# Two expert layers around attention: no output copy, scatters that skip padding, waits and memsets on other engines

### What is the reference?

```python
def _L0_ffn_ref(hidden_states, gate_weight, up_weight, down_weight, topk_idx, topk_weight):
    ...
    perm = jnp.argsort(flat_expert)
    tok_sorted = jnp.repeat(jnp.arange(n), top_k)[perm]
    group_sizes = jnp.bincount(flat_expert, length=n_experts).astype(jnp.int32)
    xs = x[tok_sorted]
    g = jax.lax.ragged_dot(xs, jnp.swapaxes(gate_weight, 1, 2), group_sizes)
    u = jax.lax.ragged_dot(xs, jnp.swapaxes(up_weight, 1, 2), group_sizes)
    hmid = jax.nn.silu(g) * u
    o = jax.lax.ragged_dot(hmid, jnp.swapaxes(down_weight, 1, 2), group_sizes)
    o = o * flat_weight[perm][:, None]
    y = jnp.zeros((n, h), dtype=x.dtype).at[tok_sorted].add(o)
    return y.reshape(b, s, h)
...
x = x + 0.5 * _L0_ffn_ref(_layernorm(x, axis=-1), ...)
x = x + _L0_attn_ref(_layernorm(x, axis=-1), ...)
x = x + 0.5 * _L0_ffn_ref(_layernorm(x, axis=-1), ...)
```

### What was edited?

The second expert stage and the attention stage write to the output tensor itself, and `final` is gone. Row numbers of padding stay out of range, and the scatter takes the gather's bounds check; the 256 spare rows, their zeroing and four small VectorE steps in `route` go. The waits for the last transfers of a stage move from GpSimd to SyncE. The zeroing of the gather buffers moves from one memset on GpSimd to four on VectorE, and each of the first four gathers waits for its own.

```diff
--- before.py
+++ after.py
@@ -45,7 +45,6 @@
 FAR = 1 << 20
 KROWS = 3 * HD + 4
 XROW = D + E
-TX = T + 2 * P
 XB = 4
 OB = 4
 IB = 4 * XB
@@ -109,7 +108,6 @@
         tidx, tidxf = sb("tidx", [P, NT * K], I32), sb("tidxf", [P, NT * K])
         twk, wd, weq = sb("twk", [P, NT * K]), sb("wd", [P, NT, E]), sb("weq", [P, NT * K, E])
         twin, twins = sb("twin", [P, NT, K]), sb("twins", [P, NT, 2])
-        trash, zero = sb("trash", [P, 2]), sb("zero", [P, 2 * D])
         onehot, cum = sb("onehot", [P, E, J]), sb("cum", [P, E, J])
         cnt = sb("cnt", [P, E])
         small = sb("small", [P, 6, E])
@@ -130,7 +128,7 @@
         s_pos, s_eq, s_valp, s_valc = sem("pos"), sem("eq"), sem("valp"), sem("valc")
         s_mm, s_ln, s_spare, s_spare_g = sem("mm"), sem("ln"), tb["spare"]["v"], tb["spare"]["g"]
         s_stat, s_mom, s_rstd = sem("stat"), sem("mom"), sem("rstd")
-        s_tin, s_wd, s_weq, s_init, s_zero = sem("tin"), sem("wd"), sem("weq"), sem("init"), sem("zero")
+        s_tin, s_wd, s_weq, s_init = sem("tin"), sem("wd"), sem("weq"), sem("init")
         s_x = [sem(f"x{k}") for k in range(4)]
         s_o = [sem(f"o{k}") for k in range(4)]
         cst, cst_r = tb["cst"], sb("cst", [P, C_END - C_KEEP])
@@ -260,10 +258,6 @@
                 ch.step(v.tensor_scalar(pair_i[:, :], pair_i[:, :], 2, None, ALU.arith_shift_right))
                 ch.step(v.tensor_copy(pair[:, 0, :], pair_i[:, :]))
 
-                ends_of = pair[:, 0, :].rearrange("p (b two) -> p b two", two=2)
-                for h in range(2):
-                    ch.step(v.tensor_scalar(trash[:, h:h + 1], routing(C_COL, 1), float(T + h * P), None, ALU.add))
-                    ch.step(v.tensor_scalar(ends_of[:, :, h], ends_of[:, :, h], trash[:, h:h + 1], None, ALU.min))
                 ch.step(v.tensor_copy(tb["tok"][:, :], pair[:, 0, :]))
 
                 ch.step(v.tensor_tensor(ended[:, :, :], last[0:1, :].unsqueeze(1).to_broadcast([1, NB + 2, E]),
@@ -303,8 +297,6 @@
                 a.dma_start(twk[:, :], wk_d).then_inc(s_tin, 16)
                 a.dma_start(x1_d[0:T, :].rearrange("(p r) n -> p (r n)", p=P),
                             x_d.rearrange("(p r) n -> p (r n)", p=P)).then_inc(s_init, 16)
-                a.wait_ge(s_zero, 1)
-                a.dma_start(x1_d[T:TX, :].rearrange("(p r) n -> p (r n)", r=2), zero[:, :]).then_inc(s_init, 16)
                 a.wait_ge(s_wd, 5)
                 a.dma_start(xn_d[:, D:XROW].rearrange("(t p) e -> p t e", p=P), wd[:, :, :]).then_inc(s_init, 16)
                 with a.Fori(0, NCH // 2) as i:
@@ -314,13 +306,12 @@
                         a.wait_ge(s_eq, q + 1)
                         a.activation(val[:, h, :, 1, :], eqc[:, h, :, :], ACT.Identity,
                                      scale=routing(C_COL, 1)).then_inc(s_valp, 1)
-                a.wait_ge(s_init, 48)
+                a.wait_ge(s_init, 32)
 
             @block.gpsimd
             def _(g):
                 ch = Chain(g, s_wd)
                 part = weq[:, :, :].rearrange("p (t k) e -> p t k e", k=K)
-                g.memset(zero[:, :], 0.0).then_inc(s_zero, 1)
                 g.wait_ge(s_tin, 32)
                 ch.step(g.tensor_scalar(twk[:, :], twk[:, :], 0.5, None, ALU.mult))
                 g.wait_ge(s_weq, 1)
@@ -480,6 +471,8 @@
                 for b in range((NB - AHEAD - 1) // NS * NS, NB):
                     go(b, b % NS)
                     ahead(b, b % NS)
+                for n in range(OB):
+                    sp.wait_ge(s_sca[n], 16 * (NB // OB))
 
             @block.gpsimd
             def _(g):
@@ -489,7 +482,10 @@
 
                 def gather(b, n, fetched):
                     g.wait_ge(s_it, fetched)
-                    if not below(b, XB):
+                    if below(b, XB):
+                        g.sem_inc(s_spare, 1)
+                        g.wait_ge(s_zero, b + 1)
+                    else:
                         g.sem_inc(s_spare, 1)
                         g.wait_ge(s_xh, b - (XB - 1))
                     g.sem_inc(s_spare, 1)
@@ -502,14 +498,11 @@
                     g.wait_ge(s_go, b + 1)
                     g.sem_inc(s_spare, 1)
                     g.indirect_dma_start(x_d, bass.IndirectOffsetOnAxis(it[:, n:n + 1], 0), ob[:, n % OB, :], None,
-                                         compute_op=ALU.add).then_inc(s_sca[n % OB], 16)
+                                         bounds_check=tok_max, oob_is_err=False, compute_op=ALU.add).then_inc(s_sca[n % OB], 16)
 
                 tok_max = g.alloc_register(f"{name}_tok_max")
                 g.reg_mov(tok_max, T - 1)
 
-                g.memset(idle[:, 0:1], 0.0)
-                g.memset(xg[:, :, :], 0.0).then_inc(s_zero, 1)
-                g.wait_ge(s_zero, 1)
                 for b in range(IB):
                     if b % XB == 0:
                         fetched = indices(b, b, b // XB)
@@ -525,9 +518,6 @@
                         gather(b, n, fetched)
                 for b in range(NB - LAG, NB):
                     scatter(b, b % IB)
-
-                for n in range(OB):
-                    g.wait_ge(s_sca[n], 16 * (NB // OB))
 
             @block.tensor
             def _(pe):
@@ -751,6 +741,9 @@
                     if there(b + 1):
                         weights_low(b + 1, (r + 1) % NS, 3)
 
+                v.memset(idle[:, 0:1], 0.0)
+                for b in range(XB):
+                    v.memset(xg[:, b, :], 0.0).then_inc(s_zero, 1)
                 for b in range(2):
                     find_new(b, b)
                     for q in range((4, 2)[b]):
@@ -1037,6 +1030,9 @@
                 with sp.Fori(0, B - 1) as b:
                     batch(b)
                 batch(B - 1)
+                sp.wait_ge(s_x2o, 16 * B)
+                for r in range(RX):
+                    sp.wait_ge(s_n2o[r], stored(B, r))
 
             @block.gpsimd
             def _(g):
@@ -1104,9 +1100,6 @@
                 with g.Fori(0, B - 1) as b:
                     batch(b)
                 batch(B - 1)
-                g.wait_ge(s_x2o, 16 * B)
-                for r in range(RX):
-                    g.wait_ge(s_n2o[r], stored(B, r))
 
             @block.tensor
             def _(pe):
@@ -1487,18 +1480,6 @@
                     finish(B - 1, t)
 
 
-def final(nc, d, out_d):
-
-    with ExitStack() as c:
-        s_out = c.enter_context(nc.semaphore("z_out"))
-        with nc.Block() as block:
-            @block.sync
-            def _(sp):
-                sp.dma_start(out_d.rearrange("(p r) n -> p (r n)", p=P),
-                             d["x2"][0:T, :].rearrange("(p r) n -> p (r n)", p=P)).then_inc(s_out, 16)
-                sp.wait_ge(s_out, 16)
-
-
 def macaron(nc, x, idx, wk, w, wqkv, bqk, bvo, wout, const, bias, out):
     with ExitStack() as c:
         sb = lambda n, shape, dt=F32: c.enter_context(nc.sbuf_tensor(n, shape, dt))
@@ -1508,13 +1489,12 @@
         tb["spare"] = {e: c.enter_context(nc.semaphore(f"spare_{e}")) for e in "vags"}
         hbm = lambda n, shape: nc.dram_tensor(n, shape, F32, kind="Internal").ap()
         xn = hbm("xn_rows", (T, XROW))
-        x1, x2 = hbm("x1_rows", (TX, D)), hbm("x2_rows", (TX, D))
-        d = {"wqkv": wqkv, "bqk": bqk, "bvo": bvo, "wout": wout, "bias": bias, "x1": x1, "x2": x2, "xn": xn}
+        x1 = hbm("x1_rows", (T, D))
+        d = {"wqkv": wqkv, "bqk": bqk, "bvo": bvo, "wout": wout, "bias": bias, "x1": x1, "x2": out, "xn": xn}
         route(nc, tb, const, idx, wk, x, x1, xn)
         moe(nc, tb, "f1", w, xn, x1)
         attend(nc, tb, d)
-        moe(nc, tb, "f2", w, xn, x2)
-        final(nc, d, out)
+        moe(nc, tb, "f2", w, xn, out)
 
 
 # ---- launch: one core; the host lays data out only ----
```

### Where does the old version spend its time?

The page is one execution under the profiler, slowest core; times in us unless marked ns, Lnnn a source line. Parts: engine busy times, 40 slices in busy tenths (PEclk is TensorE's granted clock), DMA queues, the critical chain, the costliest instruction groups (busy, mean ns, idle before and its releaser), DMA issues. The chain is left out here.

```text
span 2834.6 us, 67442 instructions
## 1 busy us (share of the span) xinstructions
PE 2424.2 (86%) x12337; PEld 1827.5 (64%) x12338; DVE 1415.7 (50%) x3703; ACT 1490.3 (53%) x3702; POOL 1404.5 (50%) x1329
## 2 busy tenths in 40 slices
PE   0218999999999927999999899898699999999994
PEld 0106888888888815566556566564578888888883
DVE  8774555455553323554654544643445555555331
ACT  0215666666665522544544545544466666666552
POOL 3434555565565510544444445444355556556552
PEclk9999999999999967999999999996899999999997
DMA  5426878787874432333333433331587878787545
GB/s 157 130 93 175 191 183 190 170 189 185 200 174 54 56 91 60 89 103 96 98 90 98 111 92 98 104 85 39 151 198 175 194 173 187 184 198 188 80 56 148
DMA packets 185348, 377.82 MB, mean 133 GB/s; under 512 B 38157, under 2 KB 89229, under 8 KB 185010
## 3 DMA queue, kind: packets, MB, share of 16 engines
q0 software_dynamic: 76416, 168.58, 30.7%
q1 hardware_dynamic: 97440, 198.30, 23.8%
q10 hardware_dynamic: 11410, 10.14, 1.2%
HBM read 236.63 MB, written 126.88 MB: 128 GB/s over the span
## 5 line engine op out<-in xcount | busy, mean ns | idle before, releaser
L504 POOL DMA_INDIRECT x_rows<-f_ob,f_it x320 | 510.6, 1596 | 578.1 <-ACT f_ob L651 243.3
L554 PE MATMUL f_psg<-f_wh,f_xh 128*128 x1280 | 535.1, 418 | 4.9 <-DVE f_xl L722 2.6
L554 PE MATMUL f_psg<-f_wh,f_xl 128*128 x1280 | 504.9, 394 | 0.0
L554 PE MATMUL f_psg<-f_wl,f_xh 128*128 x1280 | 502.0, 392 | 0.0
L496 POOL DMA_INDIRECT f_xg<-xn_rows,f_it x320 | 354.2, 1107 | 113.0 <-issue 92.9
L1395 DVE CUSTOM_DVE_ANT_0 a_psa<-a_psa,cst 128x384 f32<-128x384 f32 (+3 forms) x512 | 249.5, 501 | 243.8 <-PE a_psa L1152 226.6
L1069 POOL TENSOR_TENSOR a_pt<-a_pt 128x256 f32<-128x256 f32 (+2 forms) x384 | 267.2, 737 | 112.7 <-PE a_psc L1180 105.4
L651 ACT ACTIVATE f_ob<-f_pso,f_wcol 128x512 f32<-128x512 f32 x320 | 220.7, 690 | 193.5 <-issue 114.8
L1294 ACT ACTIVATE a_pt<-a_psb 128x256 f32<-128x256 f32 (+3 forms) x512 | 213.4, 438 | 201.7 <-PE a_psb L1215 195.6
L722 DVE TENSOR_TENSOR f_xl<-f_psx,f_xh 128x512 fp32r<-128x512 f32 x320 | 221.3, 691 | 139.0 <-ACT f_xh L632 92.5
L733 DVE TENSOR_TENSOR f_hl<-f_psh,f_hh 128x256 fp32r<-128x256 f32 x320 | 135.8, 424 | 294.1 <-ACT f_hh L658 186.9
(11 more groups left out here) (198 smaller groups left out, 4275.9 us busy)
## 6 DMA issues: line engine op xcount, KB each, us to landing
f_wraw<-w_in SPq DMA_DIRECT2D x128, 768.0 KB
a_stq<-a_qk SPq DMA_DIRECT2D x128, 144.0 KB
a_stk<-a_qk SPq DMA_DIRECT2D x128, 144.0 KB
r_xt<-x_in SPq DMA_DIRECT2D x32, 256.0 KB, 4.4
xn_rows<-r_xo SPq DMA_DIRECT2D x32, 256.0 KB, 3.0
a_xt<-x_rows SPq DMA_DIRECT2D x8, 1024.0 KB, 5.5
a_x<-x_rows SPq DMA_DIRECT2D x8, 1024.0 KB, 5.3
x_rows<-a_x POOLq DMA_DIRECT2D x8, 1024.0 KB, 5.4
```

The lines of the kernel that those rows point to most:

```text
L504: g.indirect_dma_start(x_d, bass.IndirectOffsetOnAxis(it[:, n:n + 1], 0), ob[:, n % OB, :], None, compute_op=ALU.add).then_inc(s_sca[n % O ...
L554: mm = pe.matmul(psg[:, j, :], x[:, j, k, :], w[:, cols], start=(k == 0 and n == 0), stop=(k == DC - 1 and n == 2))
```

### What were the times without the change?

| what | value |
|---|---|
| median of three runs | 2837.32 us (2832.96 to 2839.55) |
| profiled execution, its own time | 2836.31 us |
| its span | 2834.6 us |
| TensorE busy (matmuls) | 2424.2 us, 86% of the span |
| GpSimd busy | 1404.5 us, 50% |
| VectorE busy | 1415.7 us, 50% |
| HBM read / written | 236.63 MB / 126.88 MB |

### Faster or slower?

Change in run time: -1.3%.

The changed kernel takes 2802.97 us (median of four runs, 2795.05 to 2803.8), the kernel before 2837.32 us (median of three, 2832.96 to 2839.55). A fourth run of the kernel before took 5540.51 us and is left out as slow. The difference of the medians is 34.4 us; the ratio is 0.9869, with a 95% interval of 0.9851 to 0.9887: 1.3% faster. The profiled execution took 2802.7 us, its span is 2801.0 us.

The account below looks back on a forecast made before the run. TensorE was taken to set the pace inside expert stages, with seams between stages paid in full. Savings of 28 + 3 + 4 = 35 us from 2837 gave 2802 us, range 2793 to 2812 with 8 chances in 10.

Parts of the forecast that it names:

- 28 us for the copy to the output: End of the program: the copy runs with nothing beside it and takes 27.6 us to land; dropping it saves about 28 us.
- The second term: End of the program, between last scatter and copy: without a following block another 3 us go, an estimate.
- The third term: Two inner seams: with SyncE waiting, GpSimd finishes its part of the block while transfers land; 2 us each, 4 in all.
- skipped padding: Scatters of the expert stages: it saves transfers only in a stretch that TensorE bounds, so counted as nothing.
- The memset: Expert stage start: 1.92 us leave GpSimd and first gathers start earlier, but ScalarE still waits for weights; counted as nothing.
- The forecast rival: Scatters on GpSimd: the check adds 2 us to each of 320, some 40 us net lost, near 2850 us; slower: 0.03.

### Why was the prediction right?

The prediction said 2802 us, with 2793 to 2812 as its range; measured were 2802.97 us, 34.4 us less than the kernel before. Its sum was 28 us for the copy to the output, 3 for the change of block at the end and 4 for the two inner seams, the stretches between one stage and the next.

The main cause is the copy to the output, which ran alone at the end of the program: its issue stood 27.9 us before the end of the span, and 27.6 us of that were the transfer. With the copy put back alone in the changed kernel, the part behind the last scatter grew from 7.54 to 36.44 us and the kernel took 2834.8 us. With the copy dropped from the kernel before (and padding skipped in the second expert stage, whose output has no spare rows), the time fell from 2839.8 to 2811.5 us. The term was forecast as 28 us. The two runs showed 28.9 and 29.7 us at the end of their traces, and 31.8 and 28.2 us in their times.

The second term, 3 us because no block follows at the end, was right in size: from the last scatter to the copy's issue it was 10.70 us, to the end of the span it is now 7.54, so 3.2 us. The reason was not the one given. The change of block is still paid in full at the program's end, with 4.5 us of GpSimd's drain (the instruction with which an engine closes a block) after the last landing (2800.9 - 2796.4). With the copy put back as a following block, its issue again came 7.55 us after the last scatter. What shrank has two parts: with only the copy dropped and the padding of the second stage skipped, the end was 8.95 us, 1.75 less, because the last scatter landed sooner; the other 1.4 us come from the drain, which no longer waits for the landing.

The third term, 2 us at each of the two inner seams, was named rightly: GpSimd finishes its own part of the block while the transfers land. That part is a drain, 5.73 us when it follows a finished wait for scatters and 7.52 us when it starts right behind the last scatter. The size was too small: the two seams, from the last scatter or the last output stores of a stage to GpSimd's first work in the next, shortened by 3.5 and 2.0 us, 5.5 in place of 4. The step that was wrong is that skipped padding was counted as worth nothing. Inside the stages it is: the DMA share fell from 0.72 to 0.63, and TensorE stayed busy throughout. At the seam it is not: with the waits back on GpSimd and padding still skipped, the first seam was 8.96 us instead of the 11.07 of the kernel before, because the wait for the last scatter ended 2.8 us after its start and not 5.0. That scatter holds nothing but padding, so with the check it moves nothing (0 GB/s from 1000 to 1009 us).

The memset was counted as nothing, because the weights set the start of an expert stage. The weights do set the first matmul, but the move was not free there. With the memset back on GpSimd the first expert matmul of the second stage came 13.2 us after the stage's start, against 13.9 with the memset on VectorE. So hardly any of the 2.0 us of the seam after attention arrived at the next result: from the start of attention's last output stores to the first scatter of the second stage it was 34.84 us before and 34.70 to 34.81 us in three profiles with moved waits and moved memset, but 33.9 and 34.1 us with the memset back on GpSimd. Whether that matters at the end of the stage cannot be told: from those stores to the last scatter it was 807.0 us before and 802.4 to 806.5 us in the same three profiles. The expert stages took 793.2 and 795.5 us with the memset on GpSimd (795.0 and 794.8 in the changed kernel), and the times of that kernel, 2812.6 and, measured a second time, 2809.5 us beside 2805.4 for the changed kernel, do not settle a worth of a few us.

The seam before attention kept most of its gain: attention's first matmul came 38.05 us after the last scatter before and 35.46 us after, 2.6 of the 3.5 us.

The forecast rival, a check that makes scatters dearer, did not come about: 1597 ns without and 1605 ns with the check in one and the same trace. Its price was also worked out wrongly: 2 us on each of 320 scatters are 640 us, which is 62 us and not 40 above the 578 us of slack named beside it.

The terms as measured in the profiles are 31.1 us at the end and 5.5 at the seams, 36.6 in all, against a forecast of 35 and a timed difference of 34.4 us. The stages and the sorting ahead of them gave 3.0 us back in that profile. Attention alone took 3.4 us longer, and its length went from 973 to 988 us over the profiled executions, so this is not put down to the change. That the forecast lies within 1 us of the median is in part luck, since the seam term was too small by 1.5 us, 2.0 us of what it became were gone at the next stage's first scatter, and the runs of the changed kernel spread over 9 us.

### What carries over to other kernels?

Look for a transfer that runs alone behind the last compute: its whole time to landing is the gain of writing the result in place, and the row of its issue and the end of the span price it before any run. Less traffic inside a stage that TensorE filled was worth nothing here (DMA share 0.72 to 0.63, the same stage length), but the last transfer of the stage was on the path and its sooner landing was worth 2.1 us. Let an engine with a short drain wait for the last transfers of a block, so that the engine with the long drain can start it at once: 1.4 us after an expert stage and 1.9 us after attention. Follow a shorter seam up to the first result behind it, since another wait can take it back: the seam after attention lost 2.0 us and the first scatter came only 0.1 us earlier, because the weights landed only 0.2 us sooner (18.5 us after attention's last stores, before 18.7).

The traces also show a larger gain that this change leaves. In the last 120 us or so of each expert stage the changed kernel moves almost no data (DMA share 0.02, 1 GB/s), because those blocks hold only padding, and TensorE is busy for 120 of 120 us there. By an estimate from the two windows in which this was read, 120 and 110 us, that is some 230 us of the 2801; dropping those blocks was not tried.

### What did the runs show of the hardware that was not expected?

GpSimd's drain at the close of a block took 5.73 us after the wait for scatters, 3.34 us after the wait for attention's stores, and 7.52 and 6.54 us when it started right behind their issue. The drains of the other engines at the same closing of an expert stage were 7 ns (SyncE), 0.46 us (VectorE), 0.70 us (ScalarE) and 1.33 us (TensorE's weight queue). What GpSimd does in it no run here shows.

The copy from one HBM tensor to another moved 4096 x 2048 bytes = 8.39 MB in 27.6 us, which is 304 GB/s read and as much written. The Trainium skill, in DMA: Bandwidth & Descriptors, section Specifications, gives an HBM limit of about 358 GB/s for a core, as half of a stack's 716 GB/s. Each direction of the copy lies under that half, and both together, 608 GB/s, lie above it; the program ran on one core, so no run here tests how two cores share a stack.

Attention's length drifted between executions of almost the same code: 973 us in the kernel before, 977 and 980 in two profiles of the changed kernel, 988 and 980 in two profiles of the changed kernel with the memset back on GpSimd. In the longest one the mean granted clock between 1300 and 1900 us was 0.93 to 0.96, in the shortest 0.97 to 0.99, and TensorE's busy time was 13.5 us longer for the same work. What makes the clock differ no run here shows. A difference of 5 us between two versions of this kernel can therefore only be read from the stage that the edit touches, not from the whole time.
